# Order of the first loads and the row broadcasts before the second product, and a last token tile worked bank by bank

## What was changed

`first_loads` issues the first three chunks of u among the loads of w_out rather than behind them: u chunk 0, w_out block 0, u chunks 1 and 2, w_out blocks 1 to 3. The row broadcasts `stage_rows(0, GATE)` of the last half-block move behind its sixth product. The last of the 16 token tiles gets its own function: all 65 products of one bank are made before those of the next, each bank is added up and squared on its own, and the last scaling and the stores are made in quarters of 512 columns, on VectorE and ScalarE, stored through the SyncE and ScalarE queues.

```diff
@@ first_loads
-        for b in range(4):
+        load_u(0, 0)
+        load_qo(0)
+        load_u(0, 1)
+        load_u(0, 2)
+        for b in range(1, 4):
             load_qo(b)
@@
+    def last_tile():
+
+        i, c = NT - 1, lambda k: accg[:, k:k + 1]
+        pe.wait(t_rd.get(i - 2))
+        load_ln(i)
+        bk = lambda ap, b: ap[:, b * TS:(b + 1) * TS]
+        sq, nm = [], None
+        for b in range(4):
+            pe.do(lambda e, b=b: e.matmul(bk(po_(i), b), yr[:, i * 128:(i + 1) * 128],
+                                          wo2[:, b * TS:(b + 1) * TS], start=True, stop=False),
+                  count=False)
+            for j in range(HC):
+                pe.wait(t_q2[8 * i + j // 8])
+                w = (qoa if j < HC // 2 else qob)[:, j % (HC // 2) * D:(j % (HC // 2) + 1) * D]
+                t = pe.do(lambda e, j=j, b=b, w=w: e.matmul(
+                    bk(po_(i), b),
+                    q2c[(i % 2) * 8 + j // 8][:, j % 8 * 128:(j % 8 + 1) * 128], bk(w, b),
+                    start=False, stop=(j == HC - 1)), count=(j == HC - 1))
+            if b == 0:
+                finish(i - 1)
+            dv.wait(t, t_lnt[i])
+            t = dv.do(lambda e, b=b: e.scalar_tensor_tensor(
+                out=bk(lt(i), b), in0=bk(po_(i), b), scalar=c2c[:, i:i + 1], in1=bk(lt(i), b),
+                op0=ALU.mult, op1=ALU.add, accum_out=c(b)))
+            ac.wait(t)
+            sq.append(ac.do(lambda e, b=b: e.activation(
+                out=bk(po_(i), b), in_=bk(lt(i), b), func=AF.Square, accum_out=c(4 + b))))
+            dv.wait(t)
+            if b == 2:
+                dv.wait(*sq)
+                chain(...)       # sums of banks 0 to 2: c(8) part of the mean, c(9) part of the mean square
+
+        t = chain(lambda e: e.scalar_tensor_tensor(out=c(10), in0=c(3), scalar=1.0 / D, in1=c(8),
+                                                   op0=ALU.mult, op1=ALU.add),
+                  lambda e: e.tensor_mul(out=c(11), in0=c(10), in1=c(10)),
+                  lambda e: e.tensor_sub(out=c(11), in0=c(9), in1=c(11)))
+        ac.wait(t, sq[3])
+        t = ac.do(lambda e: e.activation(out=c(12), in_=c(7), func=AF.Sqrt, scale=1.0 / D,
+                                         bias=c(11)))
+        dv.wait(t)
+        t_r = chain(...)         # c(12): one over it; c(13): minus the mean times that
+        ends = []
+        for b in range(4):
+            if b % 2 == 0:
+                t = dv.do(lambda e, b=b: e.tensor_scalar(
+                    out=bk(lt(i), b), in0=bk(lt(i), b), scalar1=c(12), scalar2=c(13),
+                    op0=ALU.mult, op1=ALU.add))
+            else:
+                ac.wait(t_r)
+                t = ac.do(lambda e, b=b: e.activation(out=bk(lt(i), b), in_=bk(lt(i), b),
+                                                      func=AF.Identity, scale=c(12), bias=c(13)))
+            q, s = (sp, lslot[b // 2]) if b % 2 == 0 else (ac, lslot[2 + b // 2])
+            q.wait(t)
+            ends.append(q.dma(s, lambda e, b=b: e.dma_start(out=bk(out[i], b), in_=bk(lt(i), b))))
+        sp.wait(*ends)
@@ for n in range(NSET)
         if n == NSET - 1:
+            products(n, [5])
             stage_rows(0, GATE)
             for c in range(2):
-                load_u(0, c)
                 quant(0, c)
-            load_u(0, 2)
         combine(n, 0)
...
-        products(n, [5, 6])
+        products(n, [5, 6] if n < NSET - 1 else [6])
@@ second product
-    for i in range(NT):
+    for i in range(NT - 1):
...
-        if i + 1 < NT:
-            for c in range(8):
-                load_u(i + 1, c)
-                quant(i + 1, c)
-        finish(i)
-    sp.wait(t_out[NT - 1], t_out[NT - 2])
+        for c in range(8):
+            load_u(i + 1, c)
+            quant(i + 1, c)
+        if i < NT - 2:
+            finish(i)
+    last_tile()
+    sp.wait(t_out[NT - 2], t_out[NT - 3])
```

More of the change, by code:

```diff
@@ L1054, in mm2 @@
         t_mm2[i] = t
+    def last_tile():
[27 more added lines that the diff above has]
+                dv.wait(*sq)
+                chain(lambda e: e.tensor_reduce(out=c(8), in_=accg[:, 0:3], axis=AX.X, op=ALU.add),
+                      lambda e: e.tensor_scalar_mul(out=c(8), in0=c(8), scalar1=1.0 / D),
+                      lambda e: e.tensor_reduce(out=c(9), in_=accg[:, 4:7], axis=AX.X, op=ALU.add),
+                      lambda e: e.tensor_scalar(out=c(9), in0=c(9), scalar1=1.0 / D, scalar2=EPS,
+                                                op0=ALU.mult, op1=ALU.add))
[7 more added lines that the diff above has]
+        dv.wait(t)
+        t_r = chain(lambda e: e.reciprocal(out=c(12), in_=c(12)),
+                    lambda e: e.scalar_tensor_tensor(out=c(13), in0=c(10), scalar=-1.0, in1=c(12),
+                                                     op0=ALU.mult, op1=ALU.mult))
+        ends = []
[3 more added lines that the diff above has]
+                    out=bk(lt(i), b), in0=bk(lt(i), b), scalar1=c(12), scalar2=c(13),
+                    op0=ALU.mult, op1=ALU.add))
+            else:
[6 more added lines that the diff above has]
+        sp.wait(*ends)
@@ L1056, in load_ln @@
+    lslot = [slot(f"lo{i}") for i in range(4)]
     def load_ln(i):
```

## The program it belongs to

```python
x = L0_attn_x                                    # (8, 2048, 2048) f32
x = layernorm(x + attn_ref(x))                   # selective scan, 128 channels
# feed-forward part, 8-bit activations, ternary weights
h = x * rsqrt(mean(x * x, -1) + EPS) * w_norm
gv = act_quant(h) @ weight_quant(w_gv).T         # 2 * 8192 outputs
value, gate = split(gv, 2)
u = value * silu(gate)
out = act_quant(u) @ weight_quant(w_out).T       # 8192 -> 2048
x = layernorm(x + (x + out))
```

## Baseline

| | |
|---|---|
| time, median of 3 runs (lowest to highest) | 3147.95 us (3122.33 to 3298.08) |
| profiled execution, its own time | 3115.05 us |
| its span, slowest core (all cores) | 3113.4 us (3090.8 to 3113.4) |
| PE busy | 2708.0 us, 87% |
| DVE busy | 1954.3 us, 63% |
| ACT busy | 1648.0 us, 53% |
| chain that ended last: PE / DVE / DMA / issue / ACT | 60% / 15% / 9% / 8% / 7% |
| store of 512 KB of u, issue to landing, median | 4.2 us |
| load of 512 KB of u, issue to landing, median | 5.2 us |

### Profiler output for the unedited kernel

How to read it: one execution, slowest core, us unless ns; L and a number is a source line. 1 busy time by engine, 2 the same in 40 slices (tenths; PEclk the granted TensorE clock), 3 DMA queues, 4 the chain that set the end, 5 groups by cost and what they waited for, 6 DMA issues and landing times.

```text
span 3113.4 us, 36732 instructions; the slowest of 8 cores (3090.8 to 3113.4 us)
## 1 busy us (share of the span) xinstructions
PE 2708.0 (87%) x12080; PEld 1203.1 (39%) x12080; DVE 1954.3 (63%) x2027; ACT 1648.0 (53%) x1996; POOL 466.7 (15%) x305
## 2 busy tenths in 40 slices
PE   3354541399999999999999999999999999999998
PEld 1111210144444444444444444444444444444443
DVE  3688786678777787777778777776462342332421
ACT  3675864466767667768888888887110100100000
POOL 0000000223222222222323223221000000000000
PEclk8666665699999999999999999999999999999999
DMA  9998888567777777767788888876963242332420
GB/s 316 325 316 280 285 306 295 193 192 220 213 222 219 214 216 218 226 196 231 233 236 230 241 227 244 231 233 211 309 195 116 82 163 81 115 129 81 152 71 27
DMA packets 264524, 645.28 MB, mean 207 GB/s; under 512 B 17872, under 2 KB 165376, under 8 KB 239120
## 3 DMA queue, kind: packets, MB, share of 16 engines
q1 hardware_dynamic: 172944, 522.77, 55.5%
q10 hardware_dynamic: 86016, 83.90, 7.7%
q0 software_dynamic: 5376, 36.27, 3.5%
HBM read 540.63 MB, written 102.24 MB: 206 GB/s over the span
## 4 chain that ended last, share of the span: by engine, by line
PE 60%; DVE 15%; DMA 9%; issue 8%; ACT 7%; ACTq 1%; DVEq 0%; POOL 0%; SPq 0%; POOLq 0%
PE pvg L830 30%; PE pvg L1049 28%; DVE wop L735 4%; DMA ringb<-wgvt 4%; DMA ring<-wgvt 3%; ACT ring L764 3%; DVE sg L865 1%; DVE ub L870 1%; DVE res L451 1%; DVE sg L878 1%; DVE stk L357 1%; ACT sn L845 1%; DVE accg L266 1%; DMA ring<-xq 1%; ACT ringb L254 1%
## 5 line engine op out<-in xcount | busy, mean ns | idle before, releaser
L830 PE MATMUL pvg<-q,wop 128*128 128x512 f16 x4096 | 952.0, 380 | 7.3 <-ACT wop L725 3.5
L721 POOL TENSOR_SCALAR ring<-ring,wsc 128x1024 f32<-128x1024 f32 x254 | 437.9, 1727 | 1168.7 <-DMA ring<-wgvt 1096.1
L830 PEld LDWEIGHTS pvg<-q,wop 128*128 128x128 fp8e4 x4096 | 401.2, 98 | 497.9 <-issue 22.2
L845 ACT COPY sn<-pvg 128x512 f32<-128x512 f32 x512 | 294.5, 581 | 309.7 <-PE pvg L830 248.1
L1049 PE MATMUL pvg<-qob,Tb 128*128 128x512 fp8e4 x2048 | 444.6, 379 | 0.0
L1069 ACT ACTIVATE pvg<-Ta 128x2048 f32<-128x2048 f32 x16 | 30.1, 1882 | 775.9 <-DVE Ta L1065 775.9
L830 PE MATMUL pvg<-Ta,wop 128*128 128x512 f16 x1536 | 364.5, 380 | 15.1 <-ACT sn L845 11.1
L830 PE MATMUL pvg<-Tb,wop 128*128 128x512 f16 x1536 | 364.5, 380 | 1.2 <-ACT sn L845 1.2
L1065 DVE SCALAR_TENSOR_TENSOR Ta<-pvg,c2c,Ta 128x2048 f32<-128x2048 f32 x16 | 37.6, 2350 | 467.5 <-PE pvg L1049 467.5
L1049 PEld LDWEIGHTS pvg<-qob,Tb 128*128 128x128 bf16 x2048 | 200.6, 98 | 241.8 <-issue 0.6
L865 DVE TENSOR_TENSOR sg<-pvg,sn 128x1024 f32<-128x1024 f32 x128 | 156.8, 1225 | 174.6 <-PE pvg L830 118.5
(11 more groups left out here) (167 smaller groups left out, 2822.0 us busy)
## 6 DMA issues: line engine op xcount, KB each, us to landing
ring<-woutT SPq DMA_DIRECT2D x256, 512.0 KB, 5.4
ring<-wgvt SPq DMA_DIRECT2D x252, 512.0 KB, 6.5
ringb<-wgvt SPq DMA_DIRECT2D x77, 1024.0 KB, 11.9
u_sp<-ub ACTq DMA_DIRECT2D x128, 512.0 KB, 4.2
ring<-u_sp SPq DMA_DIRECT2D x128, 512.0 KB, 5.2
ring<-wgvt SPq DMA_DIRECT2D x51, 1024.0 KB, 12.2
res<-xn POOLq DMA_DIRECT2D x16, 1024.0 KB, 11.3
qo_sp<-qo_t ACTq DMA_DIRECT2D x128, 128.0 KB, 6.3
```

Of the source, the lines that this page charges most:

```text
L721: t = eng.do(lambda e: e.tensor_scalar(out=ap, in0=ap, scalar1=wsc[:, 1:2], scalar2=MAGIC, op0=ALU.mult, op1=ALU.add))
L830: t_pr[(n, name)] = pe.do(lambda e, k=k, w=w, m=m, o=o, first=first: e.matmul(o, w[:, k * 128:(k + 1) * 128], m[:, k * TS:(k + 1) * TS], s ...
L845: t_sn[(n, name)] = ac.do(lambda e: e.copy(out=sn[:, i * TS:(i + 1) * TS], in_=bank(h, b)))
```

## Timing with the edit

Run time stayed within half a per cent, down by 0.34%.

| | before | after |
|---|---|---|
| median of 20 runs each | 3119.89 us | 3110.01 us |
| ratio after to before, 95% interval | | 0.9966 (0.9951 to 0.9981) |
| profiled execution, its own time | 3115.05 us | 3122.72 us |
| its span, slowest core | 3113.4 us | 3121.2 us |

The change made the kernel faster by 0.34%, about 10 us. The medians are over all executions and the ratios over the undisturbed ones, since in some executions the cores of one die show a lower granted clock and take longer. The profiled execution of the changed kernel is longer than that of before all the same. On two of its cores, 6 and 7, the granted clock fell to 0.81 for the last 51 and 70 us of their matmuls; core 7 is the slowest and is shown here, so its ends are compared piece by piece and not by the span.

What follows compares the result with a forecast made beforehand. TensorE was taken to bound this part, so only the second product's two ends could give time: 4 us in front plus 4.5 us in the tail, 8.5 us off a middle near 3136, giving 3128 us, between 3100 and 3156.

Steps and rivals of the forecast that it cites:

- the tail: From the last matmul's end to the span's end: 13.6 us before, 9 after, so 4.5 us saved.
- the front: Hole before the second product's first matmul: issuing the first chunk of u about 6 us earlier saves 4 us.
- addition: Behind the last matmul: adding up the one bank left takes about 0.7 us, where it was 2.35.
- squares: Behind the last matmul: squaring the one bank left takes about 0.8 us, where it was nearly 2.
- small steps: Behind the last matmul: the small chain between squares and scaling takes about 1.5 us.
- the quarters: Behind the last matmul: scaling the last bank's quarters on two engines takes about 2 us.
- the last landing: At the kernel's end: the last 256 KB store lands about 4 us behind its issue.
- the 4.8 us: Before the second product: first matmul 3.1 us earlier, plus up to 1.7 if the granted clock holds; 4 taken.
- the chain through VectorE: Before the second product: yr ends near 2191.1, scaling and rounding the chunk takes 2.28 us, first matmul near 2193.4.
- main way to the slower side: First token tile: reordered transfers of u and w_out starve TensorE; a missed chunk costs some 10 us, some 3160 then.
- its 1.73 us: Before the second product: the row broadcasts stand behind one more product, about 1.73 us, so yr ends near 2191.1.
- the base: Whole kernel: the middle of the times before, near 3136 us, from which the forecast time was taken.

Runs made afterwards that it cites:

- the front's part of the change alone: Changed kernel with the last tile put back, so only the loads' order and row broadcasts' place differ from the kernel before; ratio 0.9995 (0.9984 to 1.0005), median 3121.37 us.

## Afterwards

### Why the prediction was right, and where it was not

The forecast was 8.5 us less, no change by the measure of 2%, with a time between 3100 and 3156 us. Measured were 3110.01 us and a ratio of 0.9966 (0.9951 to 0.9981), about 10 us less. The sum came out near, but of its two halves only one holds: the tail gave 5.2 us, the front none that was measured, and for the rest of the 10 us the traces have no place. So the nearness of 8.5 to 10 is in part luck.

**The main cause is the tail.** From the end of the last matmul to the end of the span the kernel before needs 13.74 us and the changed one 8.50, within 0.2 us on every core (the prediction had 13.6, from the start of the addition); with the last tile's part of the change alone the ratio was 0.9984 (0.9974 to 0.9994), which is these 5.2 us. The forecast was 4.5 us, by steps that stand in the trace: addition 0.75 us (forecast 0.7), squares 0.7 with the reading of the accumulator (0.8), small steps from there to the quarters 1.3 (1.5), the quarters 2.2 (2). The term that was mis-sized is the last landing: 3.1 us from the last quarter's issue to the end, where 4 were put. Computing the banks one after the other costs TensorE nothing, as forecast: the last tile's matmuls take 56.3 us in both kernels at full clock.

With the quarters scaled as in the change but stored as one piece through GpSimd's queue, the tail was 11.27 us. So the shorter work is worth 2.5 us and the quarter stores 2.8.

The Trainium skill, in "DMA: Bandwidth & Descriptors", section "Anatomy of one DMA — SWDGE (gpsimd) path", states about 2.0 us fixed per transfer plus its bytes over 436 GB/s. An estimate by it is 4.4 us for the store of 1 MB through GpSimd; the trace of the kernel before shows 6.2 us from the issue to the end. That is higher, and the measured one decides. The section is about GpSimd's path, and the quarter stores go by two other queues.

**The front's 4 us were given back.** The step that failed is the one that took 4 of the 4.8 us as kept. With an anchor that the change doesn't move, the start of the transposes of the maxima, every core can be read at the same events. In front of the first matmul the mechanism was right: with the first chunk of u issued ahead of the blocks of w_out, TensorE waits 0.80 us there in place of 4.21, the granted clock stays at 1.00 where it had fallen to a mean of 0.68 in the first 4 us, and the first 64 matmuls take 13.97 us in place of 15.66. The forecast had the chain through VectorE too, near enough: it put the first matmul at 2193.4 on a core whose anchor is at 2171.37, 22.0 us behind it, and 21.9 were measured. But tile 1's first matmul comes 86.3 us behind the anchor with the change and 86.4 without, and with the front's part of the change alone it comes at 86.6, with a ratio of 0.9995 (0.9984 to 1.0005). The prediction had read the transfers' share of 0.92 there and named it as a danger, then took off 0.8 us for it where it had to take off all.

The gain is taken back by the loads of w_out's second half, which the early start doesn't bring forward. They need the memory of the first product's buffers and are issued behind one wait, for the last stores of u and for all work of VectorE so far, the rounding of chunk 3 of u included. The first load behind that wait was issued 42.9 us behind the anchor before and 42.5 with the change, in the mean of the cores, and tile 1's first matmul came 43.5 and 43.8 us later, with the transfers at a share of 0.92 to 0.94. On the slowest core of before TensorE had no wait between its first matmul and tile 1. With the change it starts earlier and meets the same loads: 2.9 us of waits for blocks of w_out in the middle of tile 0 on the slowest core, of up to 2.0, and more for the first chunk of tile 1. On the cores that reach the passage late the new order even holds that wait open: VectorE sits 6.99 us for chunk 3 of u on the slowest core, and for no time on the slowest core of before. The kernel whose loads of w_out were 2 MB less, with chunk 3 of u ahead of the blocks left, had that wait over at 38.4 us and tile 1's first matmul at 82.32 on every core, 4.0 us earlier, with all waits for w_out gone. Those are the 4 us that the forecast had counted on. They need the wait over sooner, or fewer bytes behind it; which of the two, and in what parts, isn't shown.

The forecast's main way to the slower side, transfers that starve TensorE within the first tile, is what happened, and it cost the gain and no more. Its price doesn't add up: "some 10 us" on a base of 3136 are 3146 and not 3160, and no row is named for the 10 us.

**The row broadcasts' move works against the rest.** The forecast counted its 1.73 us as a delay of VectorE's chain and let it stand. With the loads reordered and the broadcasts left in place, the first matmul came at 20.74 us, with the broadcasts moved at 21.90. It cost 1.16 us there and nothing that was measured at tile 1 (86.2 us without the move, in one execution, and 86.3 with it).

**The level.** The predicted 3128 us lie 18 us above the measured median. Of this 16 us are the base: it was taken near 3136 us from three times, and the median of 20 is 3119.89.

**What stays open.** The two parts alone give 0.9984 and 0.9995, together 0.9979, inside the interval of the whole change but at its upper end. The traces account for 5.3 of the roughly 10 us, which would be a ratio of 0.9983, just outside that interval. On the cores that reach the passage late, the ones that set the time, the front may keep something: the four late cores of before had their first matmul 24.7 to 26.7 us behind the anchor and started tile 1 at 86.8 to 89.5, the three late ones of the changed kernel at 85.6 to 88.3. Against it, with the front's part alone the mean span of the cores was not shorter (1.2 us longer, standard error 0.8). Whether the missing 4 us are that or the spread of the measurement isn't shown.

### What to carry to other kernels

Read a hole in front of an engine together with what the stretch behind it waits for: the share of the transfers there, and the event that lets the next loads start. Here the share was 0.92, the event came 0.4 us earlier than before, and a start 2.1 us earlier was worth nothing, as the next waits took it back. Judge such a change at an event after the stretch, as the start of the next tile, not at the hole. Behind the last matmul nothing takes a gain back: less work per piece and stores that start with the first piece counted in full, 5.2 us here, half of it from the stores.

### What the runs showed of the hardware

The store of 1 MB through GpSimd's queue took 6.2 us from its issue to the end; four stores of 256 KB on two other queues, issued as the quarters were ready, took 4.8 us from the first issue to the end (3116.44 to 3121.2), the last of them 3.1.

In the profiled execution of the changed kernel the granted clock of cores 6 and 7 stood at 0.81 from 17 and 2 us behind the start of the last tile to a few us behind their last matmul, neither of the two levels of 1.2 and 2.4 GHz. Matmuls of 512 columns started 0.262 us apart there in place of 0.216, and it cost the two cores 8.4 and 11.8 us against the 841.05 us of the others. Cores 4 and 5 on the same die showed 1.00 in their last tile, and all eight cores ran the second product before it at 1.00. The Trainium skill, in "TensorE: Matmul & The Clock Gate", section "Seeing it yourself", describes such a third state, 13/16 of the clock, for the whole die once three of its cores run dense matmuls. This trace agrees on the level and not on the rest: eight cores ran dense matmuls for some 800 us at full clock, and only two cores of the die showed it.
